# ScalarE's edge-key copies one chunk of tiles after the piece's middle part

## The diff under test

The copy of the edge keys leaves `middle` and becomes a function of its own, `edge_keys`, with its wait for `idx_ready`. It runs one chunk later than the same piece's middle copy. In the prologue both are still called one after the other. The dense sum on TensorE now waits for the middle copy alone (`2 * m + 1` where it was `2 * m + 2`); GpSimd's scatter still waits for both.

```diff
@@ -682,6 +682,11 @@
                     wait(act, rest_ready, s, i, 2 * DP * body + k + 1)
                     act.activation(halves(dense[:, :, :, :], 0)[:, r, 0:nj, 0:3 * D],
                                    halves(drest[:, :, :, :], 1)[:, 0, 0:nj, :], ACT.Copy).then_inc(mid_ready.sem, 1)
+
+                def edge_keys(s, i, body, k):
+
+                    q, r = k // DP, k % DP
+                    j0, nj = PIECES[r]
                     if r == 0:
                         wait(act, idx_ready, s, i, 2 * body + q + 1)
                     act.activation(dense_b[:, r, 0:nj, 2 * ROWW - 2:2 * ROWW], ekeys[:, body % U, q, j0:j0 + nj, :],
@@ -704,16 +709,18 @@
                                 .then_inc(copied.sem, 1)
                             if k == PROD_LAG - 1 and c > 0:
                                 activations(s, i, c - 1)
-                            if k == 0 and (c - 1) % NCB in REST_WINDOWS:
-                                p = (REST_WINDOWS.index((c - 1) % NCB) + DP) % (2 * DP)
-                                u = (c - 1) // NCB
-                                if part == "loop" or u == 0 and p >= DP:
-                                    middle(s, i, u + (1 if p >= DP else 2), p)
+                            for late, copy in ((2, edge_keys), (1, middle)):
+                                if k == 0 and (c - late) % NCB in REST_WINDOWS:
+                                    p = (REST_WINDOWS.index((c - late) % NCB) + DP) % (2 * DP)
+                                    u = (c - late) // NCB
+                                    if part == "loop" or u == 0 and p >= DP:
+                                        copy(s, i, u + (1 if p >= DP else 2), p)
                         if part == "tail":
                             activations(s, i, NCH - 1)
 
                     for k in range(3 * DP):
                         middle(s, 0, k // (2 * DP), k % (2 * DP))
+                        edge_keys(s, 0, k // (2 * DP), k % (2 * DP))
                     passes(act, run)
                     hold(act, sweep_end, s, 0, 1)
                     act.load(end, ctl[0:1, 0:1])
@@ -739,7 +746,7 @@
                     r = k % DP
                     nj = PIECES[r][1]
                     wait(pe, dense_ready, s, i, m + 1)
-                    wait(pe, mid_ready, s, i, 2 * m + 2)
+                    wait(pe, mid_ready, s, i, 2 * m + 1)
                     wait(pe, sums_taken, s, i, use - 1)
                     for j in range(nj):
                         for a in range(PARTS):
```

## The program it belongs to

```python
# layer 0
msg_in = concatenate([edge_emb, node_emb[senders], node_emb[receivers]], axis=-1)
h = silu(msg_in @ W1_msg + b1_msg)
edge_messages = h @ W2_msg + b2_msg
node_messages = segment_mean(edge_messages, receivers)
hu = silu(concatenate([node_emb, node_messages], axis=-1) @ W1_upd + b1_upd)
x = layernorm(x + hu @ W2_upd + b2_upd)
# layer 1
seg_sum = segment_sum(concatenate([x[node_i], stf], axis=1), node_i)
source_node_vec = seg_sum / maximum(cnt, 1.0)
neighbor_emb = concatenate([x[node_j], ef, et], axis=1) @ W1.T + b1
neighbors_sum = relu(segment_sum(neighbor_emb, node_i))
out = concatenate([neighbors_sum, source_node_vec], axis=1) @ W2.T + b2
x = layernorm(x + out)
```

## The kernel as it stood

| | |
|---|---|
| median of 3 runs | 4901.44 us (4900.66 to 4903.77) |
| profiled execution | 4907.47 us, span 4905.9 us |
| TensorE (PE) busy | 4120.6 us, 84% |
| VectorE (DVE) busy | 3574.4 us, 73% |
| ScalarE (ACT) busy | 2688.9 us, 55% |
| GpSimd (POOL) busy | 2116.3 us, 43% |
| transposes' copies, L703 | 2600, 1534.1 us busy, mean 598 ns |
| scatters, L640 | 1612, 1881.8 us busy, mean 1167 ns |
| middle copies, L683 | 208, median 1942 ns |
| edge-key copies, L687 | 208, median 197 ns |

### Profiler output for the unedited kernel

How to read it: one execution, slowest core, us unless ns; L and a number is a source line. 1 busy time by engine, 2 the same in 40 slices (tenths; PEclk the granted TensorE clock), 3 DMA queues, 4 the chain that set the end, 5 groups by cost and what they waited for, 6 DMA issues and landing times. The chain is left out here.

```text
span 4905.9 us, 196787 instructions
## 1 busy us (share of the span) xinstructions
PE 4120.6 (84%) x79206; PEld 4027.0 (82%) x79206; DVE 3574.4 (73%) x5789; ACT 2688.9 (55%) x4626; POOL 2116.3 (43%) x1851
## 2 busy tenths in 40 slices
PE   3279898989989898989898998989995499999975
PEld 3169898989989898989898998889894489898974
DVE  3777787878877777777777787777754678887865
ACT  0146565656656565656565665656661177776750
POOL 0476555555555666555455555666501200000001
PEclk9889999999999999999999999999995599999985
DMA  9477676776777677766667677767641100000012
GB/s 389 161 267 259 227 238 222 241 244 223 237 238 248 231 247 242 244 226 231 227 232 245 223 238 239 250 231 251 234 137 36 33 9 10 10 10 10 9 25 61
DMA packets 474392, 899.43 MB, mean 183 GB/s; under 512 B 112760, under 2 KB 352162, under 8 KB 471138
## 3 DMA queue, kind: packets, MB, share of 16 engines
q1 hardware_dynamic: 368033, 599.93, 36.7%
q0 software_dynamic: 100368, 255.41, 15.7%
q10 hardware_dynamic: 5104, 31.08, 1.5%
HBM read 575.18 MB, written 311.10 MB: 181 GB/s over the span
## 5 line engine op out<-in xcount | busy, mean ns | idle before, releaser
L640 POOL DMA_INDIRECT dealt_dram<-dense,idx x1612 | 1881.8, 1167 | 1329.5 <-issue 1165.4
L703 ACT ACTIVATE tcopy<-bank 128x512 bf16<-128x512 bf16 x2600 | 1534.1, 598 | 1242.9 <-PE bank L855 1220.7
L834 PE MATMUL bank<-xin,oh 128*128 128x194 bf16 x7644 | 1093.8, 251 | 17.6 <-issue 9.6
L852 PE MATMUL bank<-ident_b,oh 128*128 128x128 bf16 x5200 | 758.0, 228 | 205.0 <-ACT tcopy L703 131.1
L779 PE MATMUL bank<-wa_parts,tcopy 128*128 128x64 bf16 x15600 | 893.9, 194 | 23.5 <-issue 23.4
L1840 ACT ACTIVATE n_adj<-bank 128x512 bf16<-128x512 f32 x1040 | 593.9, 597 | 264.4 <-PE bank L1856 264.3
L979 DVE TENSOR_TENSOR oh<-keys,iota_slot 128x1280 bf16<-128x1280 bf16 x520 | 497.6, 957 | 290.4 <-PE bank L802 277.9
L834 PEld LDWEIGHTS bank<-xin,oh 128*128 128x128 bf16 x7644 | 684.7, 118 | 28.5 <-DVE src_sum L1048 13.2
L774 PE MATMUL bank<-table,tcopy 128*128 128x64 bf16 x7644 | 647.9, 194 | 20.7 <-issue 20.6
L779 PEld LDWEIGHTS bank<-wa_parts,tcopy 128*128 128x128 bf16 x15600 | 643.4, 99 | 23.8 <-issue 23.7
L776 PE MATMUL bank<-xdw,tcopy 128*128 128x64 bf16 x7800 | 660.1, 194 | 0.0
(11 more groups left out here) (235 smaller groups left out, 8448.0 us busy)
## 6 DMA issues: line engine op xcount, KB each, us to landing
xin<-dealt_dram SPq DMA_DIRECT2D x520, 730.0 KB
dense<-edges SPq DMA_DIRECT2D x153, 768.0 KB
dense<-edges SPq DMA_DIRECT2D x51, 672.0 KB
dealt_dram<-src_sum ACTq DMA_DIRECT2D x8, 3650.0 KB, 59.8
dealt_dram<-dense,idx POOLq DMA_INDIRECT x1612
acc_dram<-dwin POOLq DMA_DIRECT2D x54, 129.0 KB
acc_dram<-src_sum SPq DMA_DIRECT2D x5, 1290.0 KB, 53.2
acc_dram<-xwin POOLq DMA_DIRECT2D x52, 97.0 KB
```

Source lines behind the costliest of these rows:

```text
L640: pool.indirect_dma_start(out=dealt[body % U], in_=dense[:, r, j, :], in_offset=None, out_offset=bass.IndirectOffsetOnAxis(ap=idx[:, body ...
L703: act.activation(tcopy[:, t % RT, :], tb[t % 2][:, 0:2 * P].bitcast(BF16), ACT.Copy)\
L834: last = pe.matmul(sbk[use % 2][:, b % 2 * W:b % 2 * W + n], oh[:, c % RO, 0, :, k], edge_part(t, a, n), start=(q == 0 and a == 0), stop=( ...
L852: pe.transpose(tt[:, m * P:(m + 1) * P], oh[:, c % RO, m, :, k], ident_b[:, :])
```

## Timing with the edit

Faster: a run takes 2.7% less time than it did.

The kernel takes 4766.17 us (4760.03 to 4778.22, 4 runs) where it took 4901.05 us (4891.90 to 4903.77, 4 runs): the ratio is 0.9731 (95% interval 0.9705 to 0.9757), 135 us less. The forecast was 4777 us, 4735 to 4835.

A forecast was written before the change was run, and what follows sets the result against it. TensorE was taken to bound the edge loop, stalling on ScalarE's transposes' copies. Gains of 76, 67 and 11 us, about 154 together, less 30 give 124 us off 4901: 4777 us, range 4735 to 4835.

The forecast's parts named there:

- The idle time of the stall: Edge loop, TensorE behind ScalarE's key copy waiting for VectorE's ranks: 24 x 3.2 us, 76 us of idle time gone.
- The clock: TensorE in the 8 us behind each such stall: granted clock 0.65, so 2.8 us more per event, 67 us.
- The shorter blockage at the other pieces: TensorE's other 113 stalls on the transposes' copies, 39 us: 0.1 us given back each, 11 us.
- The 30 us taken off: Discount on the gain of about 154 us: VectorE, nearly full in that chunk, may hold TensorE for part of it.
- The cost to the scatters: GpSimd's scatters can start up to one chunk (6 us) later; expected absorbed by its 29.21 us idle per body's start.
- The rival in which late loads cost 160 us: Next body's first chunk loads 6 to 7 us late in 25 bodies, ending at 4935 us; slower by over 0.2%: 0.04.

## Afterwards

### Why the prediction was right, and where its terms were off

The forecast was 4777 us (4735 to 4835) and the time is 4766.17 us.

**The cause.** In the kernel before, the copy of the edge keys of a body's first piece stood in ScalarE's queue between the piece's middle copy and the transposes' copies, and waited 3.2 us for VectorE's ranks, 24 times in the edge loop. With two banks for the transposes TensorE could not run ahead and stood 3.8 us, 91.2 us in all, and ran at a low clock behind each stall. The change took the time from 4901.05 to 4766.17 us. With that one key copy of eight moved a chunk later the kernel took 4775.93 us beside 4896.62 us for the old one; with the other seven moved and this one left, 4881.34 us. With no copy moved, and the ranks computed one window earlier, it took 4783.82 us. The wait is the main cause, shown from both sides. The Trainium skill, page "TensorE: Matmul & The Clock Gate", section "Architectural detail: the array is 16× 32×32, not 1× 128×128", says that ScalarE's queue is strictly first in, first out. The trace agrees: the transposes' copy started at 1560.81 us, only behind the waiting key copy, although TensorE had written its input by 1555.97. These are the rows of that body, TensorE's last transpose for the copy, the key copy, and the copy itself:

```profile
1555.75 0.22 PE L855 MATMUL bank<-ident_b,xin 128*128 128x128 bf16 x1
...
1560.68 0.22 ACT L687 ACTIVATE dense<-ekeys 128x16 bf16<-128x16 bf16 x1 [3.16 <-DVEq L957]
1560.81 0.58 ACT L703 ACTIVATE tcopy<-bank 128x512 bf16<-128x512 bf16 x1
```

**The idle time of the stall** was forecast at 3.2 us per event, 76 us in all, from ScalarE's wait. TensorE's own stall fell from 3.79 to 0.36 us, 3.4 us per event and 82 us in all. The term held, a little small.

**The clock** behind the stall was forecast at 2.8 us per event, 67 us, from a single stretch of 8 us with a granted clock of 0.65. That term was mis-sized: over all 24 stretches the mean was 0.72, so it is 2.2 us per event and 54 us. The example I read was one of the worse ones. That there is such a term is shown by making the middle copy run twice: stalls of 2.3 us instead of 0.36 cost 65 us, of which the idle time is 46 us and the clock about 27, with 12 us of other gaps gone.

**The shorter blockage at the other pieces** was forecast at 11 us. The kernel with only those seven key copies moved was 15 us faster (5 to 19), and in the trace after the change TensorE's other waits for these copies are 20 us where they were 39. It held, a little small.

**The 30 us taken off** failed in its reason. I expected VectorE, nearly full in that chunk, to hold TensorE. TensorE's waits for the low part of the hidden values (`hlow`), the largest that it has for VectorE, went from 14.4 to 15.8 us, which is nothing. What did take 22 us back is gaps in TensorE's own stream for which the profile shows no releaser, 22 of them some nine microseconds after the middle copy's start, where the kernel before had none. They split groups of matmuls that have no wait inside, and in all 22 one packet of the instruction queue starts 2.2 to 2.6 us before TensorE goes on. That points at late instructions, and is argued, not shown. So the total came out well partly by luck: one discount for the wrong reason, near the right size, and a clock term 13 us too large, made up for by two idle terms that were 6 and 8 us too small.

**The cost to the scatters**, which may start up to a chunk later, was expected to be absorbed, and it was: GpSimd waits 162.5 us for key copies, but 118.6 us of waits for VectorE are gone in exchange, its long idle time before a body's scatters (28 us at most, 30 before) stays, and VectorE waits 17.4 us for chunk loads where it waited 16.4. The rival in which late loads cost 160 us didn't appear. (Its time was added up as 4935 us; 4901 - 124 + 160 is 4937.)

### What to carry to other kernels

Look in an in-order queue for a wait that the next instruction behind it does not need: here a copy of 0.2 us with a wait of 3.2 us in front of it held up the engine that feeds TensorE. Move the wait, or bring its producer forward; both gave 110 us or more of the 135. Price a stall of TensorE at more than its idle time, and read the granted clock behind all stalls of that kind, not behind one.

### What I had not expected of the hardware

- The clock behind a stall depends on its length, and on more than its length: behind 24 stalls of 3.8 us it was 0.60 to 0.80, each time below full; behind 24 stalls of 2.3 us (one of 1.7) it was 0.79 in 16 and 1.00 in eight; behind the 24 of about 0.36 us it stayed at 1.00, as it did behind the new gaps of up to 1.7 us. Within such a stretch the rows show 0.50 for some microseconds, which is the lower of its two levels (1.2 of 2.4 GHz), and then 1.00. Three microseconds of the kernel before, behind a stall that ended at 1561.44 (TensorE's busy time, granted clock, DMA share, GB/s):

```profile
1565.00:1566.00 1.00, 1.00 (x12) 0.50 0.05 21
1566.00:1567.00 1.00, 1.00 (x21) 0.69 0.00 0
1567.00:1568.00 1.00, 1.00 (x25) 1.00 0.00 0
```

- TensorE lost 22 us to new gaps inside groups of matmuls once the stalls were gone. They follow the clock: with the first piece's middle copy made twice, seven of them stood behind the eight stalls where the clock stayed full, and none behind the 16 where it fell. So the slow stretches may have hidden whatever these gaps wait for. Of the 156 us that idle time and clock gave back, the gaps took 22.
